# Attention with two heads' output projections in every second step, in front of the values' product

## The edit

The projection at the end of every step goes. In odd steps of all batches but the first, the projections of heads i-5 and i-4 stand in front of the values' product of head i-3; even steps have none. The first batch keeps its order, and so does the end of the attention.

```diff
@@ step(b, i, par) of TensorE
                 project(b, i, 1, par).then_inc(qk_done, 1)
                 if last(b) and i == FREE_AT:
                     pe.wait_ge(v_lo, NV * NB)
+                if i % 2:
+                    output_head(*head(b, i, 5))
+                    output_head(*head(b, i, 4))
                 values(*head(b, i, 3))
                 if v_tile(b, i):
                     tile, group, t = v_tile(b, i)
@@
                     value_tile(par if i < FREE_AT else 1 - par, group, t, Vp, range(KT))
-                output_head(*head(b, i, 4))
```

## The computation

```python
q = (layernorm(x) @ Wq).reshape(b, sq, H, HD) * (1.0 / np.sqrt(HD))
k = (ctx @ Wk).reshape(b, skv, H, HD)
v = (ctx @ Wv).reshape(b, skv, H, HD)
attn = softmax(einsum('bhqd,bhkd->bhqk', q, k))
ctx2 = einsum('bhqk,bkhd->bqhd', attn, v).reshape(b, sq, H * HD)
x = x + tanh(g_xattn) * (ctx2 @ Wo)
h = silu(bit_linear(layernorm(x), w_gate)) * bit_linear(layernorm(x), w_up)
x = x + tanh(g_ffn) * bit_linear(rms_norm(h, ln_weight), w_down)
```

## Where the time went without the edit

| what | value |
|---|---|
| time, median of 3 runs | 2076.2 us (2075.92 to 2076.51) |
| the profiled execution's own time | 2075.84 us |
| its span | 2074.1 us |
| TensorE matmuls busy | 2016.2 us (97%) |
| VectorE busy | 1509.3 us (73%) |
| ScalarE busy | 1027.5 us (50%) |
| GpSimd busy | 292.5 us (14%) |
| output projection, 1536 matmuls of 512 columns | 374.8 us busy, 380 ns each |
| values' product, 1536 matmuls of 256 columns | 209.5 us busy, 273 ns each |

### Profiler output for the unedited kernel

How to read it: one execution, slowest core, us unless ns; L and a number is a source line. 1 busy time by engine, 2 the same in 40 slices (tenths; PEclk the granted TensorE clock), 3 DMA queues, 4 the chain that set the end, 5 groups by cost and what they waited for, 6 DMA issues and landing times. The chain is left out here.

```text
span 2074.1 us, 38154 instructions
## 1 busy us (share of the span) xinstructions
PE 2016.2 (97%) x13819; PEld 1359.0 (66%) x13850; DVE 1509.3 (73%) x3912; ACT 1027.5 (50%) x2321; POOL 292.5 (14%) x351
## 2 busy tenths in 40 slices
PE   4899999999999999999999999999999998999998
PEld 3566777777777777777777777777777773444443
DVE  5886666666667666777777777777766676988885
ACT  6753443444443434444444444444333336999996
POOL 0000000000000000000000000000000014666664
PEclk9999999999999999999999999999999999999999
DMA  9434343534353435354546454545443363445553
GB/s 309 112 67 87 78 106 75 106 77 103 80 100 82 102 82 102 82 121 102 122 102 123 102 120 105 114 111 113 92 92 83 92 139 83 115 115 115 115 115 92
DMA packets 520892, 219.61 MB, mean 106 GB/s; under 512 B 469888, under 2 KB 473984, under 8 KB 520576
## 3 DMA queue, kind: packets, MB, share of 16 engines
q1 hardware_dynamic: 520704, 217.17, 47.0%
HBM read 82.84 MB, written 23.07 MB: 51 GB/s over the span
## 5 line engine op out<-in xcount | busy, mean ns | idle before, releaser
L637 ACT ACTIVATE QK<-ps 128x512 f16<-128x512 f32 x256 | 152.8, 597 | 794.9 <-PE ps L1095 794.9
L1095 PE MATMUL ps<-xcT,w_k 128*128 128x256 f16 x3072 | 380.8, 274 | 5.5 <-DVE w_k L849 5.5
L1095 PE MATMUL ps<-xcT,w_q 128*128 128x256 f16 x3072 | 379.1, 273 | 4.5 <-DVE w_q L849 3.4
L1147 PE MATMUL ps<-w_o,OT 128*128 128x512 f16 x1536 | 374.8, 380 | 2.3 <-DVE w_o L849 2.3
L1095 PEld LDWEIGHTS ps<-xcT,w_q 128*128 128x128 f16 x3072 | 301.5, 98 | 94.3 <-DVE w_q L849 3.7
L1106 PE MATMUL ps<-w_v,xcT 128*128 128x512 f16 x1536 | 352.4, 379 | 4.5 <-DVE VO L817 4.5
L1095 PEld LDWEIGHTS ps<-xcT,w_k 128*128 128x128 f16 x3072 | 302.3, 98 | 42.0 <-DVE w_k L849 5.6
L645 ACT ACTIVATE Pf<-ps,nb_,bscl 128x256 f32<-128x256 f32 x512 | 283.0, 560 | 65.2 <-DVE nb_ L896 65.2
L916 DVE SCALAR_TENSOR_TENSOR QK<-ps,QK 128x512 f16<-128x512 f32 x256 | 176.6, 690 | 177.8 <-ACT QK L637 177.6
L1106 PEld LDWEIGHTS ps<-w_v,xcT 128*128 128x128 f16 x1536 | 149.8, 98 | 159.7 <-DVE VO L817 4.1
L1147 PEld LDWEIGHTS ps<-w_o,OT 128*128 128x128 f16 x1536 | 150.7, 98 | 157.4 <-issue 4.8
(11 more groups left out here) (145 smaller groups left out, 1858.2 us busy)
## 6 DMA issues: line engine op xcount, KB each, us to landing
area<-in_x_dram SPq DMA_DIRECT2D x32, 512.0 KB, 4.1
area<-in_ctx_dram SPq DMA_DIRECT2D x16, 512.0 KB, 3.8
PT<-Ps SPq DMA_TRANSPOSE x512, 2.5
x<-area SPq DMA_DIRECT2D x16, 512.0 KB, 3.0
VO<-in_L_ffn_w_gate_dram SPq DMA_DIRECT2D x32, 256.0 KB, 3.0
VO<-in_L_ffn_w_up_dram SPq DMA_DIRECT2D x32, 256.0 KB, 3.0
VO<-in_L_ffn_w_down_dram SPq DMA_DIRECT2D x32, 256.0 KB, 3.5
out_dram<-area SPq DMA_DIRECT2D x32, 256.0 KB, 2.4
```

What stands on the lines that cost most here:

```text
L1095: done = nc.tensor.matmul(QKp[i % 2][:, side * S:(side + 1) * S], w[:, i // Q, pw, kt, i % Q * P:(i % Q + 1) * P], xcT[:, par, side, pm, k ...
L1147: done = nc.tensor.matmul(Yp[t][:, :], OT[:, i % 2, po, t * P:(t + 1) * P], w_view["o"][:, i // Q, pw, i % Q, :], start=(i == 0 and (po, p ...
```

## A guess before measuring

TensorE was taken to bound the attention of the middle batches, busy 400.00 of 400.00 us. The sum was 2076.2 + 0 (middle) + 1.8 (lost in the last batch) = 2078.0 us, range 2075.3 to 2083.5.

## On the chip

About level: a run takes 0.19% more time than it did.

| what | before | after |
|---|---|---|
| time, median of 22 runs each | 2075.6 us (2072.79 to 2077.12) | 2079.43 us (2076.05 to 2081.12) |
| ratio | | 1.0019, 95% interval 1.0013 to 1.0025 |
| the profiled execution's own time | 2075.84 us | 2080.05 us |
| its span | 2074.1 us | 2078.2 us |

The account below looks back on a forecast made before the run.

Parts of the forecast that it names:

- The likeliest of the three outcomes: Whole kernel: time within 0.2% of the kernel before, chance 0.75, against faster (0.05) or slower (0.20) by over 0.2%.
- the term of the middle is 0 us: Attention of the middle batches: TensorE's work stays as it is, adding 0 us as long as no wait appears.
- the chance of a slower kernel: Slower by over 0.2%, chance 0.20: slack in the middle smaller than estimated, a 0.5 us wait coming 15 times or more.
- a wait of about 1.3 us, twice, 2.6 us in all: Last batch: TensorE's scores wait about 1.3 us for the low part of QK, again with step 11's statistics; 2.6 us.
- some 0.3 us later than now: Last batch, from step 6 on: VectorE comes some 0.3 us later, part of the wait of about 1.3 us.
- the drain can take up a part; I count 1.8 us lost: End of the attention, TensorE busy 16.97 of 20.00 us: absorbs part of the 2.6 us, leaving 1.8 us lost.
- the short waits hidden: Rival: two projections hide waits for transposed probabilities, drain 1 us shorter, 2075.2 us; faster by over 0.2% had chance 0.05.

## Review

### Why the prediction was right in its mechanism and short in its sum

The forecast was 2078.0 us with a range of 2075.3 to 2083.5 us; the measured time is 2079.43 us against 2075.6 us before, a ratio of 1.0019 with an interval of 1.0013 to 1.0025. The loss was forecast as 1.8 us and came as 3.8, about twice that. The time fell nearer to the forecast than the loss did, since the forecast started from 2076.2 us, the median of three runs; that is luck. The likeliest of the three outcomes, within 0.2%, was met at its very edge.

**Main cause.** The new order takes a projection out of every even step. In the last batch, from step 6 on, no tile of V fills the gap, so an even step has about 3.9 us of matmuls, and TensorE reaches the scores of step 7 1.3 us sooner than before. VectorE does not: two projections now hold up the values' product of odd steps, VectorE idles in front of the low part of that output (2.34 us for 0.68 us in step 3 of the last batch), loses its lead, and then has 2.2 us of statistics for the feed-forward part. TensorE waits 1.36 us at the scores of step 7 and 1.20 us at those of step 13. With the old order back in the last ten steps alone the kernel took 2074.29 us beside 2074.84 us for the kernel before; with the new order in the last batch alone it took 2078.30 us.

**It takes both halves of the edit.** The new order does two things: it shortens even steps, and it puts two projections ahead of the values' product. With one projection ahead of that product and one behind it, even steps still short, the waits came to 0.52 us in place of 2.56, and the time was 2074.93 us beside 2074.84. With one projection ahead in every step and no step shortened, they came to 0.09 us, and the time was 2075.86 beside 2074.91. The halves do not add up, as each alone stays within the slack that VectorE has.

**Step "the term of the middle is 0 us": nearly right.** TensorE's matmuls follow each other there as before. One wait of 0.37 us for transposed probabilities near 1115 us is new in the trace. It stood, with 0.23 to 0.62 us, in all four profiles that had both projections in front through the middle, and in no other. The loss of about 0.5 us in each of 15 batches, which the chance of a slower kernel rested on, did not come.

**Step "a wait of about 1.3 us, twice, 2.6 us in all": right in place and size.** Measured 1.36 and 1.20 us. VectorE's part, "some 0.3 us later than now", was 0.32 us.

**Step "the drain can take up a part; I count 1.8 us lost": wrong, in sign.** The drain, the stretch from the scores of the last head to the feed-forward part, took up nothing of the 2.6 us and became 0.52 us longer. The chain there is VectorE's: the values' product of head 12 is late behind two projections (ScalarE waits 0.94 us for it, and did not wait before), so its low part is late (0.62 us behind the start of the last scores, where it was 0.06), then the probabilities of head 14, then the row maxima of head 15 (2.68 us behind the last scores, where it was 2.12). In all eight profiles the last values' product starts 8.36 or 8.37 us behind these row maxima, so their lateness sets the length of this stretch. With one of the two projections behind the values' product they started at 1.63 us, and the drain up to the last values' product took 10.00 us in place of 11.04. The size of the growth is less sure: with the old order back in the last ten steps that stretch took 10.81 us, and in the kernel before 10.48. TensorE's idle time there is not slack; it is the wait for this same chain. Idle time of an engine absorbs a delay only if the delay does not also move what ends the idle time. With 2.6 in place of 1.8 us and the drain's 0.5, the sum would have been 2079.3 us from the forecast's 2076.2, and 2078.7 us from the 2075.6 us of the 22 runs.

**Step "the short waits hidden": small.** That way to a faster kernel named two projections hiding the waits for probabilities. A wait of 0.26 us in step 15 did vanish, a tenth of what was lost.

**What stays open.** The two stretches of the attention that the change touches are 3.36 us longer in the trace after, and the medians differ by 3.8 us. The last 0.5 us are below what the runs resolve. Moving the statistics by a step moved the waits two steps on (0.95 and 0.76 us, 2077.37 us beside 2074.84). No run had the new order with the statistics in time that is really free: put into steps 2 and 3 of the last batch, they met data that had not arrived, and the time was 2078.13 us beside 2074.91. Whether the change would then cost nothing was not shown.

### What to carry to other kernels

When work of a saturated engine is moved between steps, its sum stays and the slack of the others does not: look for the steps that are already short (here those of the last ten that lost their projection and make no tile of V), and ask whether the engine that feeds them has a lead there, and what takes it away. Of two things to do next, issue first the one whose result another engine waits for in its own order; here that was the values' product, and with the even steps short one projection ahead of it was borne while two were not. Idle time at the end of a stage is slack only for a delay that does not run through the chain that ends it.

### What the runs showed of the hardware

The end of the kernel is not the same length in every execution, for a reason that lies in TensorE's clock. The last 16 matmuls come behind an idle time of 4.6 to 4.7 us, and the granted clock falls to 1.2 GHz (0.50 of full speed) within that idle time, 0.5 to 1.9 us before they start. Windows of the kernel after; the third figure from the end is the granted clock:

```profile
2068.00:2069.00 1.00, 0.31 (x1) 0.14 (x2) 0.00 (x0) 0.00 (x0) 0.00 (x0) 0.50 1.11 211
2073.00:2074.00 1.00, 1.00 (x4) 0.36 (x3) 0.00 (x0) 0.00 (x0) 0.00 (x0) 0.50 0.00 0
2074.00:2075.00 1.00, 0.94 (x4) 0.20 (x2) 0.03 (x1) 0.00 (x0) 0.00 (x0) 0.98 0.00 0
```

Of the kernel before:

```profile
2067.00:2068.00 1.00, 1.00 (x4) 0.33 (x3) 0.00 (x0) 0.00 (x0) 0.00 (x0) 0.50 0.10 31
2068.00:2069.00 1.00, 1.00 (x5) 0.43 (x4) 0.00 (x0) 0.00 (x0) 0.00 (x0) 0.71 0.00 0
2069.00:2070.00 1.00, 1.00 (x6) 0.42 (x5) 0.00 (x0) 0.00 (x0) 0.00 (x0) 1.00 0.00 0
```

The first was back at 2.4 GHz about 5.3 us behind the start of the group, the second after 2.7 us. In eight profiles the group took 4.94 us (before), 5.03 us (one projection in front in every step) and 6.04 to 6.24 us (the others, among them two kernels that were as fast as the kernel before). So the 1.30 us in the table of the two spans go with the execution, and are not put down to the change. The Trainium skill, "TensorE: Matmul & The Clock Gate", section "What's actually happening", says that the point of the switch depends on where the work falls against a window that runs on its own, and puts the variation at 500 ns either way. That the point varies agrees; here it varies by more, from 2.7 us behind the start of the group to 5.3.
